# Two-turn TensorE loop with banks of its own for the last four units of a window attention, and statistics that don't wait for fills

### What is the reference?

```python
x = x + proj(attention_7x7_windows(qkv(group_norm(x, 32))))   # all 1x1 convolutions

def _gn(v, G=32, eps=1e-5):
    g = v.reshape(B_, G, C_ // G, H_, W_)
    m = jnp.mean(g, axis=(2, 3, 4), keepdims=True)
    s = jnp.var(g, axis=(2, 3, 4), keepdims=True)
    return ((g - m) / jnp.sqrt(s + eps)).reshape(v.shape)

qkv = jnp.einsum('bcxy,oc->boxy', xw, w_qkv)            # xw: 7x7 windows, C = 128
scores = jnp.einsum('bnhd,bmhd->bnmh', q, k) * scale    # 4 heads of 32, 49 tokens
attn = jax.nn.softmax(scores, axis=-1)                  # over the heads
out = jnp.einsum('bnmh,bmhd->bnhd', attn, v)
out = jnp.einsum('bchw,oc->bohw', out, w_proj)
```

### What does the change do?

Four things change. (1) The attention products of units 60 to 63 go into banks of the scores (two for even, two for odd units), and the projections of these units go from there to the scores' first banks (even units) or to ps_out (odd units). (2) Their projection is one matmul in FP32 for each octet in place of three passes in FP32R, and the low part of the attended values is dropped for them. (3) TensorE runs the four units as a loop of two turns; the orders on ScalarE, GpSimd and VectorE after the last scores are written out anew, VectorE takes the product of unit 63, and the last four units are stored by octets. (4) VectorE waits for GpSimd's memsets after the statistics and no longer ahead of them, and one warming matmul ahead of the mean is dropped. Below, the diff without its declarations of semaphores and without empty lines.

```diff
     EARLY = 26
     EARLY_SHARE, LATE_SHARE = EARLY / STRIPS, (STRIPS - EARLY) / STRIPS
-    WARM_COUNT, WARM_MEAN, WARM_COEF = 8, 2, 2
+    WARM_COUNT, WARM_MEAN, WARM_COEF = 8, 1, 2
     LATE_STEPS = 4
     BETWEEN, VAR, DEV, GROUP_STEPS = 2, 3, 4, 6
     COEF_STEPS = 2
...
     LEAD = 2
+    TAIL = NUNIT - 4
     LEAD_P = (LEAD + 2, LEAD + 5)
     VALUES_FROM, ATTEND_FROM = 1, 2
...
         xn_low = sb("xn_low", [P, 2, UTOK], FP32R)
         keys = sb("keys", [P, 2, UTOK + SLACK])
         queries = sb("queries", [P, 2, UTOK])
+        att_out = queries[:, :, :].rearrange("p r (a j n) -> p r a j n", j=2, n=N)
         values = sb("values", [P, RING, PAIRS, C])
         expd = sb("expd", [P, EXPS, NH, PN])
         att = sb("att", [P, RING, NH, PN])
...
         def loads_before(s):
             return (2 if s < SLOTS else 3) - (s % SLOTS == counted[-1])
-        def steps(stages):
+        def attended_banks(u):
+            return ps_o if u < TAIL else ps_s[:, 2:4, :] if u % 2 else ps_s[:, 0:2, :]
+        def projected_banks(u):
+            return ps_s[:, 0:2, :] if u >= TAIL and u % 2 == 0 else ps_o
+        def steps(stages, end=NUNIT):
             offsets = [offset for _, offset in stages]
-            for t in range(-max(offsets), NUNIT - min(offsets)):
+            for t in range(-max(offsets), end):
                 for stage, offset in stages:
                     if 0 <= t + offset < NUNIT:
                         stage(t + offset)
...
                 sp.dma_start(octet_pixels(g), x[:, g * TOK:(g + 1) * TOK]).then_inc(s_piece[o], 16)
             sp.wait_ge(s_bn, STRIPS - 4).then_inc(s_warm, 1)
             sp.wait_ge(s_bn, STRIPS).then_inc(s_warm, 1)
-            for s in range(STRIPS - 1):
-                sp.wait_ge(s_o_ps, LEAD + (s + 1) * UPS + 1)
+            for s in range(STRIPS - UPS):
+                if (s + 1) * UPS < TAIL:
+                    sp.wait_ge(s_o_ps, LEAD + (s + 1) * UPS + 1)
+                else:
+                    sp.wait_ge(s_tail, 2)
                 sp.dma_start(out[:, s * STRIP:(s + 1) * STRIP],
                              pixels[:, s % SLOTS, :]).then_inc(s_st[s % SLOTS], 16)
                 if 0 < s <= SLOTS:
                     sp.wait_ge(s_st[s - 1], 16)
                     load(s - 1 + SLOTS)
-            for u in range(NUNIT - UPS, NUNIT):
-                sp.wait_ge(s_o_ps, LEAD + min(u + 2, NUNIT))
-                if u == NUNIT - 1:
-                    sp.wait_ge(s_res, 2)
-                sp.dma_start(out[:, u * UTOK:(u + 1) * UTOK],
-                             unit_pixels(u)).then_inc(s_st[SLOTS - 1], 16)
+            for u in range(TAIL, NUNIT):
+                for o in range(2):
+                    sp.wait_ge(s_tail, 2 * (u - TAIL + 1) + o + 1)
+                    sp.dma_start(out[:, (2 * u + o) * TOK:(2 * u + o + 1) * TOK],
+                                 octet_pixels(2 * u + o)).then_inc(s_st[u // UPS % SLOTS], 16)
             for slot in range(SLOTS):
-                sp.wait_ge(s_st[slot], 16 * (1 + (UPS if slot == SLOTS - 1 else 1)))
+                sp.wait_ge(s_st[slot], 16 * (1 + (2 * UPS if slot >= TAIL // UPS % SLOTS else 1)))
         @block.gpsimd
         def _(pool):
...
                 pool.wait_ge(s_o_ps, LEAD + u - RING + 1)
                 pool.tensor_tensor(att[:, u % RING, :, :], expd[:, u % EXPS, :, :],
                                    rden[:, u % 2, :].unsqueeze(1).broadcast_to([P, NH, PN]),
-                                   ALU.mult).then_inc(s_att, 1)
+                                   ALU.mult).then_inc(s_last if u == TAIL + 1 else s_att, 1)
             def next_low_part(u):
                 if u >= RING:
                     low_part(u)
             steps([(sum_halves, -2), (sum_heads, -2), (next_low_part, 1), (normalise_attention, -3)])
+            normalise_attention(NUNIT - 3)
+            sum_halves(NUNIT - 2)
+            sum_heads(NUNIT - 2)
+            sum_halves(NUNIT - 1)
+            sum_heads(NUNIT - 1)
+            normalise_attention(NUNIT - 2)
         @block.scalar
         def _(act):
...
                 act.wait_ge(s_o_ps, LEAD + u + 1)
                 act.wait_ge(s_p[1], LEAD_P[1] + u - 1)
-                act.activation(att_high[:, u % 2, :, :, :].rearrange("p a j n -> p j a n"),
-                               ps_o[:, :, 0:PN].rearrange("p j (a n) -> p j a n", n=N),
-                               ACT.Copy).then_inc(s_oh, 1)
+                to = att_high[:, u % 2, :, :, :] if u < TAIL else att_out[:, u % 2, :, :, :]
+                act.activation(to.rearrange("p a j n -> p j a n"),
+                               attended_banks(u)[:, :, 0:PN].rearrange("p j (a n) -> p j a n", n=N),
+                               ACT.Copy).then_inc(s_oh if u < TAIL else s_o, 1)
             steps([(copy_first_k, 0), (copy_first_q, 0), (copy_second_q, 0), (copy_second_k, 0),
                    (normalise, -2), (copy_attended, -4), (next_high_part, 2), (exp, -1),
-                   (copy_first_v, -2), (copy_second_v, -2)])
+                   (copy_first_v, -2), (copy_second_v, -2)], NUNIT - 1)
+            copy_first_k(NUNIT - 1)
+            copy_first_q(NUNIT - 1)
+            copy_second_q(NUNIT - 1)
+            copy_second_k(NUNIT - 1)
+            normalise(NUNIT - 3)
+            copy_attended(NUNIT - 5)
+            exp(NUNIT - 2)
+            copy_first_v(NUNIT - 3)
+            normalise(NUNIT - 2)
+            copy_second_v(NUNIT - 3)
+            exp(NUNIT - 1)
+            copy_attended(NUNIT - 4)
+            normalise(NUNIT - 1)
+            copy_first_v(NUNIT - 2)
+            copy_second_v(NUNIT - 2)
+            copy_attended(NUNIT - 3)
+            copy_first_v(NUNIT - 1)
+            copy_second_v(NUNIT - 1)
+            copy_attended(NUNIT - 2)
+            copy_attended(NUNIT - 1)
         @block.tensor
         def _(pe):
...
             def second_v(u):
                 project_v(u, 1, ps_odd).then_inc(s_v_ps, 1)
-            def values_copied():
-                for o in range(2):
-                    pe.wait_ge(s_v_copied[o], 1).then_inc(s_v_copied[o], -1)
+            def copied(semaphore):
+                pe.wait_ge(semaphore, 1).then_inc(semaphore, -1)
             def scores(u):
                 pe.wait_ge(s_q_copied[1], 1).then_inc(s_q_copied[1], -1)
...
                                            queries[rows, u % RING, t:t + N], start=True, stop=True)
                 mm.then_inc(s_s, 1)
-            def attend(u):
-                pe.wait_ge(s_att, 1).then_inc(s_att, -1)
-                pe.wait_ge(s_res, 2).then_inc(s_res, -2)
+            def attend_in(u, banks):
                 for a in range(PAIRS):
                     for j in range(2):
                         rows = slice(j * HALF, j * HALF + N)
                         for h in range(NH):
-                            mm = pe.matmul(ps_o[h * HD:(h + 1) * HD, j, a * N:(a + 1) * N],
+                            mm = pe.matmul(banks[h * HD:(h + 1) * HD, j, a * N:(a + 1) * N],
                                            values[rows, u % RING, a, h * HD:(h + 1) * HD],
                                            att[rows, u % RING, h, a * N:(a + 1) * N],
                                            start=True, stop=True)
                 mm.then_inc(s_o_ps, 1)
+            def attend(u):
+                pe.wait_ge(s_att, 1).then_inc(s_att, -1)
+                pe.wait_ge(s_res, 2).then_inc(s_res, -2)
+                attend_in(u, ps_o)
             def project(u, o):
                 def tokens(part):
...
                     step(turn, 0)
                     step(turn, 1)
-            project_second(NUNIT - 5)
-            attend(NUNIT - 4)
-            values_copied()
-            first_v(NUNIT - 2)
-            second_v(NUNIT - 2)
-            project_first(NUNIT - 4)
-            project_second(NUNIT - 4)
-            attend(NUNIT - 3)
-            values_copied()
-            first_v(NUNIT - 1)
-            second_v(NUNIT - 1)
-            project_first(NUNIT - 3)
-            project_second(NUNIT - 3)
-            attend(NUNIT - 2)
-            project_first(NUNIT - 2)
-            project_second(NUNIT - 2)
-            values_copied()
-            attend(NUNIT - 1)
-            project_first(NUNIT - 1)
-            project_second(NUNIT - 1)
+            def project_late(u):
+                pe.wait_ge(s_o, 1).then_inc(s_o, -1)
+                tokens = att_out[:, u % RING, :, :, :].rearrange("p a j n -> p (a j n)")
+                for o in range(2):
+                    pe.matmul(projected_banks(u)[:, o, 0:TOK], w_proj[:, :],
+                              tokens[:, o * TOK:(o + 1) * TOK],
+                              start=True, stop=True).then_inc(s_p[o], 1)
+            project_second(TAIL - 1)
+            with pe.Fori(0, 2) as late:
+                pe.wait_ge(s_att, 1).then_inc(s_att, -1)
+                pe.wait_ge(s_free, 1).then_inc(s_free, -1)
```

(51 more changed lines are left out.)

### Where does the old version spend its time?

How to read it: one execution, slowest core, us unless ns; L and a number is a source line. 1 busy time by engine, 2 the same in 40 slices (tenths; PEclk the granted TensorE clock), 3 DMA queues, 4 the chain that set the end, 5 groups by cost and what they waited for, 6 DMA issues and landing times. The chain is left out here.

```text
span 648.9 us, 42121 instructions; the slowest of 8 cores (646.8 to 648.9 us)
## 1 busy us (share of the span) xinstructions
PE 570.2 (88%) x19225; PEld 526.6 (81%) x19225; DVE 577.1 (89%) x527; ACT 459.4 (71%) x643; POOL 540.9 (83%) x278
## 2 busy tenths in 40 slices
PE   0865088999999999999999999999999999999974
PEld 0554057899999999999999999999999999999963
DVE  0987856899999999999999999999999999999973
ACT  0000016888888888888888888888888888888851
POOL 9002004999999999999999999999999999999981
PEclk9976588999999999999999999999999999999996
DMA  8999910011333333333333333311111111111112
GB/s 241 334 328 332 331 41 1 1 51 38 98 93 97 94 91 91 93 100 99 99 99 100 99 99 99 99 50 51 50 49 49 50 49 49 51 49 50 49 52 101
DMA packets 12558, 64.88 MB, mean 100 GB/s; under 512 B 1392, under 2 KB 2288, under 8 KB 12528
## 3 DMA queue, kind: packets, MB, share of 16 engines
q1 hardware_dynamic: 12528, 64.56, 31.1%
HBM read 38.86 MB, written 25.69 MB: 99 GB/s over the span
## 5 line engine op out<-in xcount | busy, mean ns | idle before, releaser
L303 POOL TENSOR_TENSOR att<-expd,rden 128x1568 f32<-128x1568 f32 x64 | 226.6, 3541 | 0.0
L679 DVE RECIPROCAL rden<-den 128x392 f32<-128x392 f32 x64 | 166.6, 2603 | 11.8 <-POOL den L296 5.3
L269 POOL TENSOR_TENSOR xn_low<-pixels,xn_high 128x784 fp32r<-128x784 f32 x64 | 119.1, 1862 | 39.6 <-ACT xn_high L323 39.6
L289 POOL TENSOR_TENSOR half<-expd 128x784 f32<-128x784 f32 x64 | 121.1, 1892 | 10.8 <-ACT expd L390 10.8
L663 DVE TENSOR_REDUCE smax<-ps_scores 128x392 f32<-128x1568 f32 x64 | 113.8, 1779 | 10.1 <-PE ps_scores L488 10.1
L488 PE MATMUL ps_scores<-queries,keys 32*64 32x49 f32 x8448 | 102.8, 230 | 22.4 <-issue 9.9
L488 PEld LDWEIGHTS ps_scores<-queries,keys 32*64 32x64 f32 x8448 | 96.1, 132 | 30.5 <-issue 30.5
L670 DVE TENSOR_TENSOR expd<-smax,ps_scores 128x1568 f32<-128x1568 f32 x64 | 114.4, 1788 | 2.2
L501 PEld LDWEIGHTS ps_out<-att,values 49*32 49x32 f32 x8448 | 83.8, 105 | 28.5 <-issue 28.5
L501 PE MATMUL ps_out<-att,values 49*32 49x49 f32 x8448 | 91.2, 214 | 8.9 <-PEq L496 4.2
L390 ACT ACTIVATE expd<-expd 128x1568 f32<-128x1568 f32 x64 | 96.1, 1502 | 0.0
(11 more groups left out here) (72 smaller groups left out, 955.0 us busy)
## 6 DMA issues: line engine op xcount, KB each, us to landing
pixels<-x SPq DMA_DIRECT2D x47, 784.0 KB, 18.7
out<-pixels SPq DMA_DIRECT2D x31, 784.0 KB, 5.2
pixels<-x SPq DMA_DIRECT2D x4, 196.0 KB, 21.8
out<-pixels SPq DMA_DIRECT2D x2, 392.0 KB, 2.4
w_qkv<-w_qkv_t SPq DMA_DIRECT2D x1, 192.0 KB, 8.2
w_proj<-w_proj_t SPq DMA_DIRECT2D x1, 64.0 KB, 8.5
group<-group_mean SPq DMA_DIRECT2D x1, 64.0 KB, 8.2
```

The lines of the kernel that those rows point to most:

```text
L269: pool.tensor_tensor(xn_low[:, u % RING, :], unit_pixels(u), plain(xn_high[:, u % RING, :]), ALU.subtract).then_inc(s_low, 1)
L289: pool.tensor_tensor(half[:, :, :], a[:, 0:2, :], a[:, 2:4, :], ALU.add).then_inc(s_half, 1)
L303: pool.tensor_tensor(att[:, u % RING, :, :], expd[:, u % EXPS, :, :], rden[:, u % 2, :].unsqueeze(1).broadcast_to([P, NH, PN]), ALU.mult). ...
L679: dve.reciprocal(rden[:, u % 2, :], den[:, u % 2, :]).then_inc(s_r, 1)
```

### What were the times without the change?

| what | value |
|---|---|
| time, median of 3 | 650.43 us (650.3 to 650.68) |
| profiled execution, own time | 650.74 us |
| its span, slowest core | 648.9 us |
| TensorE, VectorE, GpSimd, ScalarE busy | 88%, 89%, 83%, 71% |
| granted TensorE clock, 630 to 640 us | 0.88 of full |
| granted TensorE clock, 640 to 649 us | 0.50 of full |
| half sums, one (GpSimd) | 1892 ns |
| head sums, one (GpSimd) | 1032 ns |
| product of exp and reciprocal, one (GpSimd) | 3541 ns |
| reciprocal, one (VectorE) | 2603 ns |
| broadcast subtraction, one (VectorE) | 1788 ns |
| residual add, one (VectorE) | 562 ns |
| exp, one (ScalarE) | 1502 ns |

### What was predicted before the run?

The prediction took the tail, where engines wait for one another over shared banks, as what the change shortens: 650.4 - 9.4 (tail) + 1.0 (loop branches) - 0.3 (warming matmul) = 641.7; it forecast 641.8 us, between 640.0 and 645.5.

### Faster or slower?

Run time went down by 1.5%.

The kernel takes 641.12 us (median of four) where it took 650.55 in the same comparison; the ratio is 0.9849, with an interval of 0.983 to 0.9868. One of the four executions, of 654.96 us, had four cores at a lower mean clock (0.91 to 0.95) and is left out of the ratio, as all such slow executions are. The profiled execution took 640.42 us, with a span of 638.6 us on its slowest core (648.9 before).

A forecast was written before the change was run, and what follows sets the result against it.

The forecast's parts named there:

- the cost of the loop: Tail on TensorE: branches of the two-turn loop over the last four units give back about 1 us of the gain.
- this serial ring: Tail before the change: engines wait for one another; unit 60's attention product starts only after a residual add frees its banks.
- Product att of unit 61 on GpSimd: Tail: GpSimd takes this product of exponential and reciprocal first, until 620.0 us.
- Head sums of unit 63: Tail on GpSimd: half and head sums of unit 63 follow those of unit 62 (623.0) and end at 626.0 us.
- Product att of unit 62: Tail on GpSimd: this product comes after the sums of unit 63 and ends at 629.5 us.
- Product att of unit 63 on VectorE: Tail: after two residual adds (629.8), VectorE ends this product at 631.6 us, taking the 1.8 us of its broadcast subtraction.
- the last attention product: Tail on TensorE: it ends at 633.1 us and its copy at 634.0.
- the last add: End of the tail: two FP32 passes of 0.66 us each end at 635.9, this residual add at 636.5, 9.4 us earlier.
- The clock: TensorE idles less after the change, so its clock should hold; no separate size was given.
- the earlier start: Statistics: they already wait 7.7 us for loads after the fills, so starting them earlier changes nothing.
- the warming matmul: Ahead of the mean in the statistics: one warming matmul less is worth at most 0.66 us, about 0.3.
- The forecast of the tail: Last four units: the last residual add ends 9.4 us earlier than 645.94, of which loop branches give back about 1 us.

### Why was the prediction right?

The forecast was 641.8 us, faster with 0.94; measured were 641.12 us, 9.4 us less than before. The mechanism was right and one step of it, the cost of the loop, was wrong. Below, the tail is the time from the start of the last broadcast subtraction to the end of the last residual add. In it, each unit goes through the exponential, the sums and the reciprocal, their product (att), the attention product and the projection on TensorE with a copy between them, and the residual adds.

**Main cause: banks of their own for the attention product.** Before, product, copy, projection and residual adds of one unit used the same two banks, and the next unit's product waited for the last add. The forecast said that this serial ring sets the end and that own banks break it. With the banks shared again in the changed kernel, and only the orders moved that the sharing needs, the time went back to 0.998 of the kernel before. On the four cores at full clock the tail rose from 18.6 to 23.7 us, and as a mean of all eight to 24.6; one turn of the ring took 4.75 us. With own banks alone (three passes, the last product on GpSimd, and the old orders of GpSimd and ScalarE put back; the loop and the new orders of TensorE and VectorE kept) the tail was 21.4 us where the kernel before has 28.0, so 6.6 of the 9.4 us. What own banks bring without the loop was not tried.

**The chain, link by link.** The forecast's times were counted from a last subtraction at 618.22; it came at 617.19, so 1.03 us is to be added to the measured ones, which is done in brackets. Product att of unit 61 on GpSimd: forecast end 620.0, measured 618.98 (620.01). Head sums of unit 63: 626.0, measured 625.01 (626.04). Product att of unit 62: 629.5, measured 628.49 (629.52). Product att of unit 63 on VectorE: 631.6, measured 630.58 (631.61). Down to here the durations of the page before were enough. Then the last attention product ended at 632.74 (633.77) for 633.1, and the last add at 636.17 (637.2) for 636.5: 0.7 us late, because the projection of unit 61 ran until 629.67 and held TensorE.

**The step that was wrong: the loop as a cost.** The sum had "branches of the two-turn loop give back about 1 us", a term that no row of before showed. The size is near the 0.7 us, but the cause is another: a gap of 0.83 us inside the attention product of unit 61, after 68 of its 128 matmuls, which the same operations in straight code show as well (1.15 us, after 69). The three cores that ran through this product without a gap had tails of 18.3 to 18.4 us, the five with gaps of 0.3 to 0.8 us 18.6 to 19.0. Skipping the conditional parts and jumping back cost little: the second turn starts 0.2 us after the first one's last projection. And the alternative is dearer. Written out as straight code the kernel's tail took 21.9 us instead of 18.6 (21.2 on the one core at full clock), since TensorE stopped for 1.1 to 2.4 us in the last attention product, on all eight cores at the same instruction, and on seven the clock fell in it or behind it. The loop's second turn runs instructions that have been run, and has no such gap. So here the loop is a gain of 3.3 us in the tail as a mean.

The stops are waits for instructions, as far as timing can show it: all 41 in the traces of the changed kernel and its variants, the gap in unit 61 among them, end 1.3 to 1.7 us after a transfer of 0.02 MB on an instruction queue has ended. The place belongs to the code: with one warming matmul more, over 500 us earlier, the gap in unit 61 comes after 66 matmuls instead of 68. Nothing in the page before pointed to it. There the four attention products stood in straight code too, and the same queue has a transfer behind each of them (at 622.88, 628.41, 634.69 and 640.53 us). But each product ran in one piece, as TensorE waited 0.75 to 1.95 us for other engines ahead of each.

The Trainium skill (Runtime: NRT & Kernel Launch, Instruction fetch mechanics) says that instructions are refilled in blocks of 16 KiB by a DMA queue of the sequencer; the trace agrees, with single transfers of 0.02 MB on queue q8. The same section calls the cost of crossing a block mostly hidden; here the measurement differs, with stops of up to 2.35 us in the written-out tail. It also says that kernels prefer full unrolling where they can, as a taken branch to a target outside the two blocks at hand stalls the fetch; here the written-out tail was 3.3 us slower than the loop, so the measurement decides.

**The single pass and the product on VectorE.** With three passes and the low part put back the tail rose by 1.1 us. With the last product att put back to GpSimd it rose by 1.1 us on cores at full clock and by 1.9 us as a mean, for the clock fell again on half of the cores. These two and the new orders on GpSimd and ScalarE are the 2.8 us that own banks alone don't bring (21.4 to 18.6); the orders weren't tried apart.

**The clock.** Forecast: TensorE idles less, so it holds. It did: from 635 us on the kernel before had a granted clock of 0.76 and then 0.50, the changed one 1.00 to its last add. It is a consequence and a second payment, not the first cause: with shared banks four cores kept the full clock and still lost 5.1 us.

**The statistics.** Forecast: the earlier start is worth nothing, the warming matmul 0.3 us. VectorE started at 7.3 instead of 15.7 us and, on the slowest cores, ended its last aggregate 0.04 us later than before; the wait for fills was turned into waits for loads (15.7 and 7.7 us became 22.4). From the last aggregate to the first maximum over the heads it is 11.28 us as a mean over the 24 cores that were traced with the old statistics and 11.01 over the 40 with the changed ones: 0.27 us, as forecast. The whole time can't resolve that (a ratio of 0.9853 with the old statistics, 0.9849 without).

**Where the number was lucky.** The forecast of the tail was 9.4 less 1.0, so 8.4 us; measured were 8.7 on the slowest cores and 9.4 as a mean. Two things outside the forecast helped. From the last residual add to the end took 2.5 us instead of 3.0, with a last store of 196 KB instead of 392 KB; that the smaller store is the cause was not tried. And the last subtraction came 0.4 us earlier as a mean, because the clock fell at 105 to 108 us on one core and not on four, which costs a core about 1.5 us; whether the change has a part in that is not shown. The profiled executions so lie 10.3 us apart, and the medians 9.4.

### What carries over to other kernels?

When a tail is a ring of stages through one pair of PSUM banks, look for banks whose last reader is done, and let neighbours alternate: here the scores' banks came free with the last subtraction, and that, with the orders it allows, was worth 6.6 us of the tail, where a shorter projection was worth 1.1 and a quicker last product 1.1 to 1.9. Before writing a tail out as straight code, look for gaps that the profile puts down to "issue" inside runs of many small matmuls; a short loop over the same code can be faster than the straight code, as it was here by 3.3 us. Near the end an idle time of TensorE can cost twice, once itself and once through the clock of what follows, so read the granted clock by stretches along with the waits.

### What did the hardware show that was not expected?

- Small matmuls in code that runs for the first time (a weight load and a matmul each, 128 pairs in 1.4 us) can outrun their instructions. Written out, the tail had gaps of 0.3 to 1.2 us in the product of unit 61 on six cores and of 1.1 to 2.4 us in that of unit 63 on all eight, each at one place of the code whatever the core. The loop took away the second. Every such gap ended 1.3 to 1.7 us after the end of an instruction transfer of 0.02 MB, which itself took 0.9 to 1.9 us.
- The granted clock fell for about 3 us on some cores and not on others in the same run (0.66 from 104 to 109 us on four cores before and on one of the changed kernel). From the first maximum over the heads to the last subtraction the 49 cores without such a drop took 517.6 to 518.0 us, in the traces of all eight kernels, and the 15 with one took 519.1 to 519.4. So a drop makes a core late by about 1.5 us, and cores of one kernel differ by it.
